# Routing written out round by round, with counts and ranks taken inside it

## What was changed

The route stage is written out instead of looped. It reads the attention output without a copy and writes `x1_sb` and `xn_sb` directly. GpSimd computes the root and a shift, and ScalarE applies the normalisation and copies the logits out of PSUM. VectorE makes the one-hot maps of a round in fp32, sums them and keeps the running count per round of 4 tiles. TensorE counts inside the round, and VectorE reads the ranks two rounds later, at the head of its round. The slots stage keeps the tile arithmetic, adds the first slot of the chosen expert to the rank, one group of experts after the other, and lets the scatters begin after group 0. 30 of the 64 scatters, before 14, now stand inside the slots stage. The diff is cut to its core, the new code; the old code that it replaces stands in the functions above:

```diff
...
+def phase_route(nc, sems, x, o_sb, out_w, out_b, routers, x1_sb, xn_sb, lg_sb, top_val, hot, before, rank, ones, ident,
...
+            def root(t):
+                pool.wait_ge(norm, BN * (t + 1))
+                if t >= 2:
+                    pool.wait_ge(applied, GT * (t - 1))
+                pool.tensor_tensor(minus[:, t % 2, :], mv[:, t % 2, :, 0], neg_one[:, :], ALU.mult).then_inc(roots, 1)
+                pool.tensor_tensor(rstd[:, t % 2, :], veps[:, t % 2, :], neg_half[:, :], ALU.pow).then_inc(roots, 1)
+                pool.wait_ge(roots, 3 * t + 2)
+                pool.tensor_tensor(shift[:, t % 2, :], minus[:, t % 2, :], rstd[:, t % 2, :], ALU.mult).then_inc(roots, 1)
...
+            def count(t):
+                pe.wait_ge(chosen, PICKS * (t + 1))
+                to = ps_l[t % 2][:, :, GE:2 * GE]
+                pe.matmul(to, tri[:, :], both[:, t % 2, :, :], start=True, stop=False)
+                for i in range(GT - 1):
+                    pe.matmul(to[:, i + 1:GT, :], ones[:, :], both[:, t % 2, i:i + 1, :].to_broadcast([P, GT - 1 - i, GE]), start=False, stop=False)
+                pe.matmul(to, ones[:, :], before[:, t:t + 1, :].to_broadcast([P, GT, GE]), start=False, stop=True).then_inc(counted, 1)
+
...
+            turn_o(1)
+            for t in range(N):
+                if t + 1 < N:
+                    project(t + 1)
+                turn_x(t)
+                if t + 2 < N:
+                    turn_o(t + 2)
+                logits(t)
+                if t:
+                    count(t - 1)
+            count(N - 1)
...
+            def apply(t):
+                act.wait_ge(roots, 3 * (t + 1))
+                for i in range(GT):
+                    nc.scalar.activation(xn_sb[:, t * GT + i, :], x1_sb[:, t * GT + i, :], ACT.Identity, bias=shift[:, t % 2, i:i + 1],
+                                         scale=rstd[:, t % 2, i:i + 1]).then_inc(applied, 1)
+
...
+            def keep_logits(t):
+                act.wait_ge(routed, t + 1)
+                nc.scalar.copy(lg_sb[:, tiles(t), :], ps_l[t % 2][:, :, 0:GE]).then_inc(lg_kept, 1)
+
+            keep_o(0)
+            keep_o(1)
+            apply(0)
+            for t in range(N):
+                keep_x(t)
+                if t + 2 < N:
+                    keep_o(t + 2)
+                keep_logits(t)
+                if t + 1 < N:
+                    apply(t + 1)
...
+            def measure(t):
+                v.wait_ge(projected, t + 1)
+                v.wait_ge(x_b_ready, t + 1)
+                v.tensor_tensor(flat(x1_sb[:, tiles(t), :]), flat(ps_y[:, :, :]), flat(x_in[:, t % 2, :, :]), ALU.add).then_inc(x1_ready, 1)
+                v.wait_ge(x1_ready, t + 1)
+                for i in range(GT):
+                    v.bn_stats(stats[:, t % 2, i, :], x1_sb[:, t * GT + i, :]).then_inc(norm, 1)
+                if t >= 2:
+                    v.wait_ge(roots, 3 * (t - 1))
+                for i in range(GT):
+                    v.wait_ge(norm, BN * t + i + 1)
+                    v.bn_aggr(mv[:, t % 2, i, :], stats[:, t % 2, i, :]).then_inc(norm, 1)
+                v.wait_ge(norm, BN * t + 2 * GT)
+                v.tensor_scalar(veps[:, t % 2, :], mv[:, t % 2, :, 1], EPS, None, ALU.add).then_inc(norm, 1)
+
+            def top(t):
+                v.wait_ge(lg_kept, t + 1)
+                v.wait_ge(topped, TOPS * t)
+                if t:
+                    v.wait_ge(chosen, PICKS * t)
                 for i in range(GT):
                     for g in range(G):
-                        v.max(val8[:, i, g, :], ps_l[p][:, i, g * E:(g + 1) * E]).then_inc(topped.sem, 1)
-                v.wait_ge(topped.sem, topped.at(t, 1 + G * GT))
-                hold(v, gate)
+                        v.max(val8[:, i, g, :], lg_sb[:, t * GT + i, g * E:(g + 1) * E]).then_inc(topped, 1)
+                v.wait_ge(topped, TOPS * t + G * GT)
                 for i in range(GT):
                     for g in range(G):
-                        v.max_index(idx8[:, i, g, :], val8[:, i, g, :], ps_l[p][:, i, g * E:(g + 1) * E]).then_inc(topped.sem, 1)
-                v.wait_ge(topped.sem, topped.at(t, 1 + 2 * G * GT))
-                hold(v, gate)
-                v.tensor_copy(top_val[:, bass.ds(t * GT, GT), :, :].rearrange("q n g k -> q (n g) k"),
-                              val8[:, :, :, 0:TOPK].rearrange("q n g k -> q (n g) k")).then_inc(topped.sem, 1)
-                v.tensor_copy(top_idx[:, bass.ds(t * GT, GT), :, :].rearrange("q n g k -> q (n g) k"),
-                              idx8[:, :, :, 0:TOPK].rearrange("q n g k -> q (n g) k")).then_inc(topped.sem, 1)
-            staged(v, N, normalise, top)
-
-
...
+                v.tensor_copy(idx_f[:, :, :, :].rearrange("q n g k -> q (n g) k"),
+                              idx8[:, :, :, 0:TOPK].rearrange("q n g k -> q (n g) k")).then_inc(topped, 1)
+                v.tensor_copy(top_val[:, tiles(t), :, :].rearrange("q n g k -> q (n g) k"),
+                              val8[:, :, :, 0:TOPK].rearrange("q n g k -> q (n g) k")).then_inc(topped, 1)
+                v.wait_ge(topped, TOPS * (t + 1))
+                for r in range(TOPK):
+                    v.tensor_tensor(hot[r][:, tiles(t), :, :].rearrange("q t g e -> q (t g) e"),
+                                    idx_f[:, :, :, r:r + 1].rearrange("q t g k -> q (t g) k").to_broadcast([P, GT * G, E]),
+                                    iota_e[:, :].unsqueeze(1).to_broadcast([P, GT * G, E]), ALU.is_equal).then_inc(chosen, 1)
+                v.wait_ge(chosen, PICKS * t + TOPK)
+                if t >= 2:
+                    v.wait_ge(counted, t - 1)
+                v.tensor_tensor(both[:, t % 2, :, :], hot[0][:, tiles(t), :, :].rearrange("q t g e -> q t (g e)"),
+                                hot[1][:, tiles(t), :, :].rearrange("q t g e -> q t (g e)"), ALU.add).then_inc(chosen, 1)
+                v.wait_ge(chosen, PICKS * t + TOPK + 1)
+                v.tensor_reduce(group[:, :], both[:, t % 2, :, :].rearrange("q t e -> q e t"), X, ALU.add).then_inc(chosen, 1)
+                v.wait_ge(chosen, PICKS * t + TOPK + 2)
+                v.tensor_tensor(before[:, t + 1, :], before[:, t, :], group[:, :], ALU.add).then_inc(chosen, 1)
+
+            def place(t):
+                v.wait_ge(counted, t + 1)
+                v.wait_ge(ranked, 2 * TOPK * t)
+                for r in range(TOPK):
+                    v.tensor_tensor(own[:, r, :, :, :].rearrange("q t g e -> q t (g e)"), ps_l[t % 2][:, :, GE:2 * GE],
+                                    hot[r][:, tiles(t), :, :].rearrange("q t g e -> q t (g e)"), ALU.mult).then_inc(ranked, 1)
+                v.wait_ge(ranked, 2 * TOPK * t + TOPK)
+                for r in range(TOPK):
+                    v.tensor_reduce(rank[:, tiles(t), :, r:r + 1].rearrange("q t g a -> q (t g) a"),
+                                    own[:, r, :, :, :].rearrange("q t g e -> q (t g) e"), X, ALU.add).then_inc(ranked, 1)
+
+            v.wait_ge(set_up, 6)
+            measure(0)
+            for t in range(N):
+                if t >= 2:
+                    place(t - 2)
+                if t + 1 < N:
+                    measure(t + 1)
+                top(t)
+            place(N - 2)
+            place(N - 1)
+
+
...
-            did(v.memset(before[:, 0, :], 0.0))
             did(v.memset(ones_f[:, :], 1.0))
...
             v.wait_ge(counted, 1)
             did(v.tensor_scalar(tiles_f[:, :], ps_n[:, 0:GE], 1.0, float(P - 1), ALU.max, ALU.add))
...
+            for g in range(G):
+                for r in range(TOPK):
+                    did(v.tensor_tensor(at_start[r][:, :, g, :], hot[r][:, :, g, :],
+                                        starts[:, g, :].unsqueeze(1).to_broadcast([P, NT, E]), ALU.mult))
+                settle()
+                for r in range(TOPK):
+                    did(v.tensor_reduce(start[:, :, g, r:r + 1], at_start[r][:, :, g, :], X, ALU.add))
+                settle()
+                did(v.tensor_tensor(pos[:, :, g, :], rank[:, :, g, :], start[:, :, g, :], ALU.add), f"pos{g}")
...
+            v.wait_ge(made, 1)
...
+            pe.matmul(ps_n[:, 0:GE], ones[:, :], before[:, NT // GT, :], start=True, stop=True).then_inc(counted, 1)
...
+            pool.wait_ge(step, n["pos0"])
             scatter_tokens(pool, 0, 0, SCATTERS_EARLY, xn_sb, pos, slots_x, scattered[0])
...
-SCATTERS_EARLY = 14
+SCATTERS_EARLY = 30
...
+                hot = [held(routed, f"hot{r}", [P, NT, G, E]) for r in range(TOPK)]
+                before = held(routed, "before", [P, NT // GT + 1, GE], BF16)
+                rank = held(routed, "rank", [P, NT, G, TOPK])
+                ones = held(routed, "ones", [P, P], BF16)
...
```

More of the change, by code:

```diff
@@ L999, in phase_route @@
         x_in = ph.sb("x_in", [P, 2, GT, D])
[L1000 to L1007, removed]
+        o_t = ph.sb("o_t", [P, KD, GP])
+        xn_t = ph.sb("xn_t", [P, KD, GP])
+        stats = ph.sb("stats", [P, 2, GT, 6])
```

(160 more changed lines are left out.)

108 lines of the change are left out of this document (17 added, 91 removed).

## The program it belongs to

```python
x = x + _L0_attn_ref(_layernorm(x, axis=-1), ...)      # ends with out @ out_w.T + out_b
x = x + _L0_ffn_ref(_layernorm(x, axis=-1), ...)
...
def _moe_group(x2, router_w, wg, wu, wd, top_k):       # called for both groups of experts
    logits = x2 @ router_w
    scores = jax.nn.softmax(logits, axis=-1)
    expert_weights, expert_indices = lax.top_k(scores, top_k)
    flat_e = expert_indices.reshape(-1)
    flat_w = expert_weights.reshape(-1)
    flat_t = jnp.repeat(jnp.arange(T), top_k)
    order = jnp.argsort(flat_e)
    tok = flat_t[order]
    xs = x2[tok]
    group_sizes = jnp.bincount(flat_e, length=n_experts).astype(jnp.int32)
    gate = lax.ragged_dot(xs, wg, group_sizes)
    up = lax.ragged_dot(xs, wu, group_sizes)
    ys = lax.ragged_dot(jax.nn.silu(gate) * up, wd, group_sizes)
    ys = ys * flat_w[order][:, None]
    return jnp.zeros_like(x2).at[tok].add(ys)
```

## Baseline

| what | us |
|---|---|
| median of three runs | 4191.81 |
| the profiled execution's own time | 4191.53 |
| its span in the trace | 4189.8 |
| route, first DMA to the barrier | 1772.30 to 1865 |
| slots, first VectorE operation to `pos` ready | 1865.15 to 1897.15 |
| scatters of group 0, first to last issued | 1897.45 to 1986.75 |
| experts of group 0, first matmul | 1992.23 |
| busy in the whole span: TensorE, VectorE, ScalarE, GpSimd | 83%, 59%, 50%, 28% |

### Profiler output for the unedited kernel

How to read it: one execution, slowest core, us unless ns; L and a number is a source line. 1 busy time by engine, 2 the same in 40 slices (tenths; PEclk the granted TensorE clock), 3 DMA queues, 4 the chain that set the end, 5 groups by cost and what they waited for, 6 DMA issues and landing times. The chain is left out here.

```text
span 4189.8 us, 115443 instructions
## 1 busy us (share of the span) xinstructions
PE 3488.6 (83%) x41173; PEld 1836.4 (44%) x41175; DVE 2471.7 (59%) x5229; ACT 2102.0 (50%) x4024; POOL 1172.5 (28%) x2400
## 2 busy tenths in 40 slices
PE   8699999999999999760888966632779699898999
PEld 5223222232222232250655643522667566544678
DVE  7788888888888888672212257465245432235433
ACT  2488888888888888630433423311600122354332
POOL 1222222222222222026347852701633233110000
PEclk9799999999999999985999988555955699899999
DMA  1000000000000000733575533344722200233353
GB/s 54 7 6 6 6 6 6 7 6 7 6 6 7 6 6 6 263 111 121 163 233 172 164 105 137 113 148 149 253 66 74 80 10 0 101 130 130 115 184 124
DMA packets 274341, 345.03 MB, mean 82 GB/s; under 512 B 36768, under 2 KB 185248, under 8 KB 274208
## 3 DMA queue, kind: packets, MB, share of 16 engines
q1 hardware_dynamic: 237840, 288.88, 21.3%
q0 software_dynamic: 15888, 46.16, 3.6%
q10 hardware_dynamic: 20480, 8.40, 0.7%
HBM read 198.11 MB, written 135.79 MB: 80 GB/s over the span
## 5 line engine op out<-in xcount | busy, mean ns | idle before, releaser
L945 DVE TENSOR_REDUCE att_maxes<-att_ps_m 128x1 f32<-128x512 f32 x2048 | 1308.0, 685 | 231.5 <-PE att_ps_m L789 224.1
L900 ACT ACTIVATE att_prob<-att_ps_s 128x512 f32<-128x512 f32 x2048 | 1105.6, 599 | 222.8 <-PE att_ps_s L799 210.2
L799 PE MATMUL att_ps_s<-att_q_t,att_k_t 99*128 99x512 bf16 x2048 | 687.2, 386 | 8.7 <-ACT att_prob L900 7.9
L810 PE MATMUL att_ps_o<-att_prob,att_v_h 128*32 128x512 f32 x4096 | 546.3, 605 | 0.7 <-ACT att_prob L900 0.7
L787 PE MATMUL att_ps_m<-att_k_t,att_q_t 48*128 48x512 bf16 x1024 | 399.0, 390 | 16.2 <-DVE att_maxes L945 11.5
L789 PE MATMUL att_ps_m<-z_sb 48*128 48x512 bf16 x1024 | 399.5, 390 | 0.0
L787 PEld LDWEIGHTS att_ps_m<-att_k_t,att_q_t 48*128 48x128 bf16 x1024 | 94.6, 92 | 610.2 <-DVE att_maxes L945 508.1
L698 POOL CAST att_max_parts<-att_neg_max 128x4 bf16<-128x4 f32 x128 | 24.8, 194 | 1154.7 <-DVE att_neg_max L952 1154.7
L1574 DVE TENSOR_TENSOR experts_h<-experts_gs,experts_ps_g 128x128 f32<-128x128 f32 x192 | 55.2, 288 | 425.7 <-ACT experts_gs L1555 425.7
L799 PEld LDWEIGHTS att_ps_s<-att_q_t,att_k_t 99*128 99x128 bf16 x2048 | 157.7, 96 | 281.3 <-ACT att_prob L900 134.5
L1527 PE MATMUL experts_ps_g<-w_gu,experts_x_t 128*128 x768 | 220.3, 410 | 34.2 <-issue 19.8
(11 more groups left out here) (359 smaller groups left out, 6344.3 us busy)
## 6 DMA issues: line engine op xcount, KB each, us to landing
xf_t<-logits_t SPq DMA_DIRECT2D x16, 2048.0 KB, 8.4
slots_x<-zeros SPq DMA_DIRECT2D x97, 256.0 KB, 3.2
experts_xs<-slots_x SPq DMA_DIRECT2D x48, 512.0 KB
slots_y<-experts_y SPq DMA_DIRECT2D x48, 512.0 KB
logits_t<-sstat_logit SPq DMA_DIRECT2D x64, 256.0 KB
proj<-comb_pr SPq DMA_DIRECT2D x8, 1600.0 KB
mix_pr<-proj SPq DMA_DIRECT2D x32, 400.0 KB
gram_qk_in<-proj SPq DMA_DIRECT2D x32, 256.0 KB
```

Of the source, the lines that this page charges most:

```text
L799: pe.matmul(ps_s[bank(p, i)][:, :], k_t[0:ROWS, p, tile * P:(tile + 1) * P], q_t[0:ROWS, p, chunk * W:(chunk + 1) * W], start=True, stop=T ...
L810: mm = pe.matmul(ps_o[i * VW:(i + 1) * VW, :], v_h[:, p, group * GK + i, :], prob[:, (j * GK + i) % (RING * GK), :], start=(group == 0), s ...
L900: nc.scalar.activation(prob[:, i % (RING * GK), :], ps_s[bank(p, i)][:, :], ACT.Exp, scale=SCALE).then_inc(expd.sem, 1)
L945: v.tensor_reduce(maxes[:, p, tile, c:c + 1], ps_m[bank(p, i)][:, :], X, ALU.max).then_inc(reduced.sem, 1)
```

## Expected

VectorE was taken to set the route stage's pace, and its slots work up to pos to precede the first scatter. The sum -24 +4 +5 = -15 us from 4191.8 was rounded to the careful side, 4178 us, range 4169 to 4188.

## Timing with the edit

Run time stayed within half a per cent, down by 0.2%.

The changed kernel took 4186.42 us (median of 11 runs, 4184.19 to 4188.99), the kernel before 4194.81 in 11 runs beside it (4191.16 to 4201.43). The ratio is 0.998 with a 95% interval of 0.9972 to 0.9988: about 8 us faster, a fifth of one per cent.

The account below looks back on a forecast made before the run.

Parts of the forecast that it names:

- The slots stage: From its first VectorE operation to pos ready: 32 us falls to about 8, so pos comes 24 us sooner within the stage.
- Normalisation, its wait and the logits' copy: VectorE's route round: norm application 1.38 us, wait for GpSimd's root 1.13 and logits copy 0.42 go, together 2.9 us.
- The nine small operations for maps, counts and ranks: Added to VectorE's route round, each of at most 256 elements: 3.1 us together with their waits.
- The round stays near 9.5 us: VectorE's route round, 9.47 us before: 2.9 us taken out and 3.1 us added leave it about the same.
- tail: End of the route stage: the last round now ends with a count and two rank passes, letting the stage end 4 us later.
- Stalls of the scatters: GpSimd's scatters beside group 1's products and the subtraction for the weights: 5 us more of stalls.
- The later `w_d` load: Now behind 30 scatters instead of 14, it should still land before the scatters end.
- The strongest way to a slower kernel: Waits between the nine operations lengthen VectorE's round by 2.5 us or more: 20 us over eight rounds, 4198 us; slower given 0.08.

## Looking back

### Why the prediction was right in direction and wrong in size

It forecast 4178 us, 15 us saved by its sum from 4191.8; the kernel took 4186.42 and saved about 8, since the kernel before took 4194.81 in the runs beside it. The direction was right, the size was not. The time lies inside the stated range of 4169 to 4188, near its upper end, but one step of the sum failed.

The main cause of the miss is a collision of VectorE with GpSimd. In four of the five steady rounds of the route stage one short VectorE operation started while GpSimd added the bias to the loaded tokens, and it ended only after GpSimd did: 7.6 us lost in five rounds. The round took 10.73 us where it was forecast near 9.5. Without the bias addition the changed kernel took 4179.22 us (4177.14 to 4182.77; the ratio to the kernel before was 0.9965, 0.9951 to 0.9978, so about the 15 us of the forecast), and its round 9.14, which is 7.9 us in five rounds. Another 2.7 us, by which its trace stood ahead at the first residual addition, are not put down to the bias addition. The kernel before lost nothing that the times show to the same addition: without it, it took 4194.01 us against 4195.61, within the interval.

Behind the collision stands a choice: the change makes VectorE's round lighter and then fills it again with the counting, so that VectorE sets the pace of the route stage (busy for 51.78 of 53.67 us in five rounds) and every us that it stands is lost. With the written-out route alone, maps, counts and ranks left in the slots stage, the kernel took 4183.94 us, as fast as the whole change; its round fell from 9.32 to 7.33 us, with TensorE busy 39.67 of 40 us. Against that kernel, counting inside the rounds shortened the slots stage by 24.8 us and brought the start of that stage 23.8 us later. About a third of the 23.8 are the 7.6 us of the collision.

The steps, one by one:

- The slots stage was to fall from 32 to about 8 us up to `pos`, the slots of the tokens. It fell to 7.10. Right.
- Normalisation, its wait and the logits' copy were to take 2.9 us out of VectorE's round: 1.8 of work and 1.1 of waiting. Right: with the written-out route alone, and no bias addition, VectorE was busy for 5.56 us a round, before for 7.34, and the wait was gone. Where nothing was added in their place, the round fell by 2.0 us only, as TensorE then set it.
- The nine small operations for maps, counts and ranks were put at 3.1 us. Without the bias addition they took 3.5 us a round (in five rounds: comparisons 3.8, sums 2.1, counts 3.0, running sums 1.1, products 3.7, reductions 3.7), a little more, and the round, 9.14, was within the 9.5. Some of that is luck: VectorE stood idle for 1.98 us in each old round, of which the forecast took out the 1.13 us of waiting for the root, and for 0.31 in this one, so some 0.5 us went that no term had counted.
- "The round stays near 9.5 us" is the step that failed. It priced every operation alone. In four of five rounds one operation, the new sum of the maps or the cast of the indices that the old round already had, met GpSimd's 2.4 us bias addition and stood until it ended: 2.47 in place of 0.42 us, 1.81 in place of 0.17. The round became 10.73. The page "SBUF — State Buffer" of the Trainium skill, section "Who interferes with whom", says that a VectorE instruction with two SBUF inputs contends with a GpSimd instruction that reads SBUF, that a cast can in a two-port mode, and that whoever issues first blocks the other. The trace agrees: both operations began after GpSimd's and stood (the 2.47 and the 1.81 us), and two of the bias additions, which began beside a comparison with two SBUF inputs, took 2.60 and 2.49 us in place of 2.35. In which mode the cast ran, no row shows. The same forecast had allowed for VectorE stalling GpSimd's scatters, and did not ask what GpSimd does to VectorE.
- The stage was to end 4 us later by its last round. That tail cost 5.9 us; with the rounds (7.4) and a later first residual addition (1.1) the stage ended 14.5 us later, counted from its first DMA. The later start was not foreseen.
- Stalls of the scatters were put at 5 us more; from `pos` to the experts' load it became 2.9, of which 2.3 were stalls and 0.7 a longer pause of the scatters at the end of the slots stage (3.62 us against 2.96). Here the sum was too careful, and that covered the tail's 1.9. The later `w_d` load cost nothing that the trace shows.

Put together, -24.9 (slots), +1.2 (start), +7.4 (rounds), +5.9 (tail) and +2.9 (scatters) make -7.5, which within rounding is the 7.4 us by which the experts' first load of tokens came sooner; the forecast had -15. The rounds, put at nothing, are the whole gap; what the other terms were off by cancels. The strongest way to a slower kernel had named a longer VectorE round, at 2.5 us, by the waits between the small operations. The round did grow, by 1.4 us, but not by those waits.

What remains open: which part of the rewriting (the norm on ScalarE, the logits' copy there, the copies left out, the loop written out) brings how much of the 2.0 us a round was not separated. And every run without the bias addition leaves `out_b` out of the result; no run added it at another place or time, so what a complete kernel without the collision takes was not measured.

### What to carry to other kernels

Before work is moved into a stage that runs, ask which engine sets its round and which would after the move: the 25 us taken from the slots stage here were worth little, since the engine that sets the route stage's round had to do them. Price a VectorE operation with two SBUF inputs, or a cast in SBUF, together with what GpSimd does at that time. And measure the parts of a change apart: here the written-out route alone was as fast as the whole.

### What was not expected of the hardware

A scatter issued by GpSimd took 4.00 us beside a VectorE comparison with two SBUF inputs that ran 3.38 us. Three others beside VectorE operations with two SBUF inputs took 1.91, 2.88 and 3.38 us, and the remaining 60 took 0.96 or 0.97, those beside a reduction of the same 3.38 us among them. The page "SBUF — State Buffer" of the Trainium skill, section "Who interferes with whom", infers that such two-input operations do not stall descriptor generation. For these indirect scatters the measurement decides: they did wait, though the rows do not tell whether for their descriptors, which would go against that sentence, or for the offsets that they read from SBUF.

The cost of a collision depends on who sets the pace. With the written-out route alone the cast also stretched (1.15 to 1.61 us in four rounds), but leaving the bias addition out won only 0.2 us a round: TensorE set that round, and VectorE stood idle for 0.86 us of it with the addition and for 1.60 without.
